# Per-channel circular convolution with group norm: 112 data rows spread over the partitions, moved in three strided transfers

## The diff under test

The 112 rows of data go to partitions that are spread over the tile. Even partitions (64 rows), partitions 1, 5, 9, ... (32 rows) and partitions 35, 39, ... 95 (16 rows) hold data; partitions 3 to 31 and 99 to 127 in steps of four hold zeros. Every load and every store of a half unit becomes three transfers, 64, 32 and 16 rows of 10,752 bytes, and both move 112 rows instead of 128 and 112. The zero rows are written once: units 0 and 1 load 32 rows with zeros among them as the third piece, ScalarE zeroes slots 2 and 3, and GpSimd slots 4 and 5; the loads of units 2 to 5 wait for that. The taps become 64 rows of 3,072 bytes instead of 64 of 2,688, go to the lower partitions, and are copied by VectorE to the upper ones. The bias is loaded as 128 rows from HBM instead of one broadcast row. The constant matrices are built by memsets alone.

```diff
+QUARTER = SIDE // 2
+LANES = ((4, 5, 6, 3), (0, 1, 2, 3))
+SHARED = 3
+SPARE_ROWS = ((3, QUARTER), (P - QUARTER + 3, P))
+PIECES = ((0, P, 2, 0), (1, P, 4, 64), (35, 99, 4, 96))
+WIDE = (3, P, 4)
+WIDE_ROWS = 32
+WIDE_SLOTS = (0, 1)
+def row_of(i):
+
+    q, g, j = i // QUARTER, i % QUARTER // 4, i % 4
+    return 8 * LANES[q][j] + g
...
                 if n >= XS:
-                    sp.wait_ge(out_stored[n % XS][h], 16 * (n // XS))
-                sp.dma_start(xt[:, n % XS, h, :], x[n, :, h, :]).then_inc(x_loaded[n % XS][h], 16)
+                    sp.wait_ge(out_stored[slot][h], 16 * len(PIECES) * (n // XS))
+                for a, b, step, row in PIECES[:2]:
+                    sp.dma_start(xt[a:b:step, slot, h, :], x[n, row:row + len(range(a, b, step)), h, :]
+                                 ).then_inc(x_loaded[slot][h], 16)
+                if n in WIDE_SLOTS:
+                    a, b, step = WIDE
+                    sp.dma_start(xt[a:b:step, slot, h, :], wide[n, :, h, :]).then_inc(x_loaded[slot][h], 16)
+                else:
+                    a, b, step, row = PIECES[2]
+                    sp.dma_start(xt[a:b:step, slot, h, :], x[n, row:DATA, h, :]).then_inc(x_loaded[slot][h], 16)
...
-                sp.dma_start(runs[SIDE:P, g % 2, BLOCK:BLOCK + RUN], taps[g]).then_inc(taps_loaded[g % 2], 16)
+                sp.dma_start(runs[0:SIDE, g % 2, 0:BLOCK], taps[g]).then_inc(taps_loaded[g % 2], 16)
...
-                sp.dma_start(out[u, :, h, :], xt[EDGE:EDGE + DATA, u % XS, h, :]).then_inc(out_stored[u % XS][h], 16)
+                for a, b, step, row in PIECES:
+                    sp.dma_start(out[u, row:row + len(range(a, b, step)), h, :], xt[a:b:step, u % XS, h, :]
+                                 ).then_inc(out_stored[u % XS][h], 16)
...
             for n in range(2, XS):
+                sp.wait_ge(slot_zeroed[n], 1)
...
+            nc.gpsimd.memset(xt[:, 4, :, :], 0.0).then_inc(slot_zeroed[4], 1)
...
             add_means(LEAD_COEF)
+            nc.gpsimd.memset(xt[:, 5, :, :], 0.0).then_inc(slot_zeroed[5], 1)
...
-                side = runs[SIDE:P, g % 2, BLOCK:BLOCK + RUN]
-                nc.vector.tensor_copy(runs[0:SIDE, g % 2, 0:RUN], side)
-                nc.vector.tensor_copy(runs[0:SIDE, g % 2, RUN:BLOCK], side[:, 0:BLOCK - RUN]).then_inc(taps_laid, 1)
+                src = runs[0:SIDE, g % 2, 0:BLOCK].rearrange("k (t j c) -> k t j c", j=4, c=CG)
+                dst = runs[SIDE:P, g % 2, BLOCK:TAPS].rearrange("k (t j c) -> k t j c", j=4, c=CG)
+                nc.vector.tensor_copy(dst[:, :, 0:SHARED, :], src[:, :, 0:SHARED, :])
+                nc.vector.tensor_copy(dst[:, 0:8, SHARED, :], src[:, 8:16, SHARED, :]).then_inc(taps_laid, 1)
...
+            for n in (2, 3):
+                nc.scalar.memzero(xt[:, n, :, :]).then_inc(slot_zeroed[n], 1)
             act.wait_ge(consts_set, 2)
```

More of the change, by code:

```diff
@@ L24 @@
 SIDE = P // PAR
-EDGE = SIDE - H
+QUARTER = SIDE // 2
+LANES = ((4, 5, 6, 3), (0, 1, 2, 3))
+SHARED = 3
+SPARE_ROWS = ((3, QUARTER), (P - QUARTER + 3, P))
 DATA = PAR * H
+PIECES = ((0, P, 2, 0), (1, P, 4, 64), (35, 99, 4, 96))
+WIDE = (3, P, 4)
+WIDE_ROWS = 32
+WIDE_SLOTS = (0, 1)
 BP = 8
@@ L38 @@
 BLOCK = SIDE * CG
-RUN = H * CG
 TAPS = PAR * BLOCK
@@ L52, with is_data, build @@
 ACT_CH = (1, 3, 5, 7, 9, 11)
+def row_of(i):
+    q, g, j = i // QUARTER, i % QUARTER // 4, i % 4
+    return 8 * LANES[q][j] + g
+def is_data(p):
+    return not (p % 4 == 3 and any(a <= p < b for a, b in SPARE_ROWS))
 def through(channels, u, c):
     return u * len(channels) + sum(k <= c for k in channels)
-def build(nc, x, taps, bias, out):
+def build(nc, x, wide, taps, bias, out):
     with ExitStack() as ctx:
@@ L97, in build @@
         p_var = psum("p_var", [P, 512])
+        slot_zeroed = [sem(f"slot_zeroed{s}") for s in range(XS)]
         x_loaded = [[sem(f"x_loaded{s}_{h}") for h in range(HALVES)] for s in range(XS)]
@@ L146, in load @@
                     return
+                slot = n % XS
                 if n >= XS:
-                    sp.wait_ge(out_stored[n % XS][h], 16 * (n // XS))
-                sp.dma_start(xt[:, n % XS, h, :], x[n, :, h, :]).then_inc(x_loaded[n % XS][h], 16)
+                    sp.wait_ge(out_stored[slot][h], 16 * len(PIECES) * (n // XS))
[8 more added lines that the diff above has]
+                    sp.dma_start(xt[a:b:step, slot, h, :], x[n, row:DATA, h, :]).then_inc(x_loaded[slot][h], 16)
             def load_taps(g):
-                sp.dma_start(runs[SIDE:P, g % 2, BLOCK:BLOCK + RUN], taps[g]).then_inc(taps_loaded[g % 2], 16)
+                sp.dma_start(runs[0:SIDE, g % 2, 0:BLOCK], taps[g]).then_inc(taps_loaded[g % 2], 16)
             def store(u, h):
@@ L166, in _ @@
             load_taps(0)
-            sp.dma_start(bias_all[:], bias.broadcast_to([P, C])).then_inc(bias_loaded, 16)
+            sp.dma_start(bias_all[:], bias).then_inc(bias_loaded, 16)
             for n in range(2, XS):
+                sp.wait_ge(slot_zeroed[n], 1)
                 for h in range(HALVES):
@@ L184, in _ @@
                 for h in range(HALVES):
-                    sp.wait_ge(out_stored[s][h], 16 * len(range(s, UNITS, XS)))
+                    sp.wait_ge(out_stored[s][h], 16 * len(PIECES) * len(range(s, UNITS, XS)))
         @block.gpsimd
@@ L193, in chained @@
                 pool.wait_ge(pool_link, next(link))
[L195 to L207, removed]
+            part = 1.0 / (H * SUBS // BP)
+            for m, value in ((neg_mean, -part), (avg, 1.0 / COUNT), (avg_dev, part)):
+                chained(nc.gpsimd.memset(m[:], 0.0))
+                for par in range(PAR):
+                    side = slice(par * SIDE, (par + 1) * SIDE)
+                    chained(nc.gpsimd.memset(m[side, side], value))
+                for a, b in SPARE_ROWS:
+                    chained(nc.gpsimd.memset(m[:, a:b:4], 0.0))
             nc.gpsimd.memset(three_halves[:], 1.5).then_inc(consts_set, 1)
             pool.wait_ge(consts_set, 2)
+            nc.gpsimd.memset(xt[:, 4, :, :], 0.0).then_inc(slot_zeroed[4], 1)
             def add_means(n):
@@ L278, in stats @@
                     if b == 0:
-                        dve.wait_ge(x_loaded[n % XS][h], 16 * (n // XS) + 16)
+                        dve.wait_ge(x_loaded[n % XS][h], 16 * len(PIECES) * (n // XS + 1))
                     ins = nc.vector.bn_stats(st[:, n % RS, h, b, :], xt[0:P, n % XS, h, b * ROW:(b + 1) * ROW])
@@ L452 @@
     x = np.asarray(x)
+    rows = np.array([row_of(p % SIDE) for a, b, step, _ in PIECES for p in range(a, b, step)])
+    sides = np.array([p // SIDE for a, b, step, _ in PIECES for p in range(a, b, step)])
     xs = x.reshape(PER_GROUP, BP, PAR, GROUPS, HALVES, CH, H, W).transpose(3, 0, 2, 6, 4, 1, 5, 7)
     xs = np.ascontiguousarray(xs).reshape(UNITS, PAR, H, HALVES, FREE)
-    padded = np.zeros((UNITS, P, HALVES, FREE), np.float32)
-    padded[:, EDGE:SIDE] = np.roll(xs[:, 0], -EDGE, axis=1)
-    padded[:, SIDE:SIDE + H] = xs[:, 1]
+    placed = xs[:, sides, rows]
+    held = [is_data(p) for p in range(*WIDE)]
+    wide = np.zeros((len(WIDE_SLOTS), WIDE_ROWS, HALVES, FREE), np.float32)
+    wide[:, held] = placed[list(WIDE_SLOTS), PIECES[2][3]:]
     w = np.asarray(L0_conv_weight).reshape(GROUPS, CG, H)
-    lag = (np.arange(SIDE)[:, None] - np.arange(H)[None, :]) % H
-    ws = np.ascontiguousarray(np.take(w, lag, axis=2).transpose(0, 2, 3, 1).reshape(GROUPS, SIDE, RUN))
-    bs = np.ascontiguousarray(np.asarray(L0_conv_bias).reshape(1, C))
+    side_rows = np.array([row_of(i) for i in range(SIDE)])
+    lag = (side_rows[:, None] - side_rows[None, :]) % H
+    ws = np.take(w, lag, axis=2).transpose(0, 2, 3, 1)
+    ws = np.where(np.array([is_data(i) for i in range(SIDE)])[:, None], ws, np.float32(0))
+    ws = np.ascontiguousarray(ws).reshape(GROUPS, SIDE, BLOCK)
+    bs = np.zeros((P, C), np.float32)
+    bs[[is_data(p) for p in range(P)]] = np.asarray(L0_conv_bias)
     nc = bacc.Bacc("TRN2", target_bir_lowering=False, num_devices=1)
-    arrays = {"x": padded, "taps": ws, "bias": bs}
+    arrays = {"x": placed, "wide": wide, "taps": ws, "bias": bs}
     aps = [nc.dram_tensor(k, a.shape, F32, kind="ExternalInput").ap() for k, a in arrays.items()]
@@ L472 @@
     got = run_bass_kernel_spmd(nc, [arrays], core_ids=[0]).results[0]["out"]
-    got = got.reshape(UNITS, PAR, H, HALVES, FREE)
-    got = np.stack([np.roll(got[:, 0], EDGE, axis=1), got[:, 1]], axis=1)
-    got = got.reshape(GROUPS, PER_GROUP, PAR, H, HALVES, BP, CH, W).transpose(1, 5, 2, 0, 4, 6, 3, 7)
+    y = np.empty((UNITS, PAR, H, HALVES, FREE), np.float32)
+    y[:, sides, rows] = got
+    got = y.reshape(GROUPS, PER_GROUP, PAR, H, HALVES, BP, CH, W).transpose(1, 5, 2, 0, 4, 6, 3, 7)
     return np.ascontiguousarray(got).reshape(B, C, H, W)
```

## What the kernel has to compute

```python
# x (32, 384, 56, 56), weight (384, 1, 56, 1), bias (384,), all float32
def _gn(v, G=32, eps=1e-5):
    B_, C_, H_, W_ = v.shape
    g = v.reshape(B_, G, C_ // G, H_, W_)
    m = jnp.mean(g, axis=(2, 3, 4), keepdims=True)
    s = jnp.var(g, axis=(2, 3, 4), keepdims=True)
    return ((g - m) / jnp.sqrt(s + eps)).reshape(v.shape)

def conv(x, weight, bias):           # depthwise, circular along H
    x_cat = jnp.concatenate([x, x[:, :, :-1, :]], axis=2)
    out = jax.lax.conv_general_dilated(x_cat, weight, window_strides=(1, 1), padding='VALID',
              dimension_numbers=('NCHW', 'OIHW', 'NCHW'), feature_group_count=x.shape[1])
    return out + bias[None, :, None, None]

x = x + conv(_gn(x), weight, bias)
```

## Where the time went without the edit

| | before |
|---|---|
| time, median of 3 runs | 850.24 us |
| profiled execution: its time / span | 844.72 us / 843.0 us |
| DMA queue q1, share of 16 engines | 98.9% |
| bytes read from and written to HBM | 181.86 MB, 154.14 MB |
| busy: PE, DVE, ACT, POOL | 705.4 (84%), 727.3 (86%), 662.6 (79%), 577.1 us (68%) |
| chain that ended last: DMA, DVE, ACT, POOL | 60%, 17%, 10%, 5% |
| VectorE idle waiting for a load of `xt` | 84.8 us |
| SyncE's load issues waiting for a store to land | 152.5 us |

### One profiled run, no edit

The page is one execution under the profiler, slowest core; times in us unless marked ns, Lnnn a source line. Parts: engine busy times, 40 slices in busy tenths (PEclk is TensorE's granted clock), DMA queues, the critical chain, the costliest instruction groups (busy, mean ns, idle before and its releaser), DMA issues.

```text
span 843.0 us, 8606 instructions
## 1 busy us (share of the span) xinstructions
PE 705.4 (84%) x1920; PEld 555.3 (66%) x1920; DVE 727.3 (86%) x1602; ACT 662.6 (79%) x1026; POOL 577.1 (68%) x1114
## 2 busy tenths in 40 slices
PE   0699888887898888878889888889888888888895
PEld 0477666665676666756667667667767666767684
DVE  7899877888888989888988889998899988889862
ACT  0799778787787777878778878888988877878893
POOL 3388667666676665766667766767766766766775
PEclk9999999999999999999999999999999999999999
DMA  9999999999999999999999999999999999999977
GB/s 347 413 350 397 406 407 407 417 424 415 400 389 398 403 412 402 391 393 402 401 413 415 415 417 427 423 418 419 417 422 425 419 414 415 414 406 416 407 249 247
DMA packets 37572, 336.57 MB, mean 399 GB/s; under 512 B 4624, under 2 KB 4752, under 8 KB 6800
## 3 DMA queue, kind: packets, MB, share of 16 engines
q1 hardware_dynamic: 37520, 336.02, 98.9%
HBM read 181.86 MB, written 154.14 MB: 399 GB/s over the span
## 4 chain that ended last, share of the span: by engine, by line
DMA 60%; DVE 17%; ACT 10%; POOL 5%; issue 5%; PE 1%; SPq 0%; POOLq 0%
DMA xt<-x 33%; DMA out<-xt 27%; DVE st L280 9%; ACT xn L355 7%; DVE xt L304 4%; ACT kept L364 3%; POOL xt L248 3%; PE conv L428 1%; DVE runs L289 1%; DVE runs L288 1%; POOL newt L240 0%; POOL rstd L241 0%; POOL newt L239 0%; POOL shift L242 0%; POOL newt L238 0%
## 5 line engine op out<-in xcount | busy, mean ns | idle before, releaser
L428 PE MATMUL conv<-xn,runs 128*128 128x448 f32 x1536 | 660.3, 572 | 66.0 <-ACT xn L355 50.3
L428 PEld LDWEIGHTS conv<-xn,runs 128*128 128x128 f32 x1536 | 511.4, 347 | 147.4 <-ACT xn L355 77.2
L280 DVE BATCH_NORM_STATS2 st<-xt 128x6 f32<-128x336 f32 x1024 | 451.7, 494 | 86.2 <-DMA xt<-x 84.8
L248 POOL TENSOR_TENSOR xt<-xt,kept 128x448 f32<-128x448 f32 x384 | 436.3, 1143 | 102.9 <-ACT kept L364 102.9
L355 ACT ACTIVATE xn<-xt,shift,rstd 128x672 f32<-128x672 f32 x512 | 462.6, 942 | 47.3 <-POOL shift L242 47.3
L304 DVE SCALAR_TENSOR_TENSOR xt<-conv,bias_all,xt 128x448 f32<-128x448 f32 x384 | 256.7, 669 | 17.9 <-PE conv L428 17.8
L364 ACT ACTIVATE kept<-conv,bias_all 128x448 f32<-128x448 f32 x384 | 233.3, 620 | 9.3 <-PE conv L428 8.7
L345 ACT ACTIVATE std<-var,eps 128x8 f32<-128x8 f32 x64 | 19.3, 301 | 98.1 <-DVE var L294 97.7
L404 PEld LDWEIGHTS p_mean<-msum,neg_mean 128*128 128x128 f32 x128 | 19.5, 191 | 95.8 <-POOL msum L217 81.5
L404 PE MATMUL p_mean<-msum,neg_mean 128*128 128x8 f32 x128 | 25.1, 269 | 60.8 <-POOL msum L217 60.8
L238 POOL TENSOR_TENSOR newt<-r 128x8 f32<-128x8 f32 x64 | 12.8, 200 | 63.4 <-DVE r L299 62.5
(11 more groups left out here) (31 smaller groups left out, 97.7 us busy)
## 6 DMA issues: line engine op xcount, KB each, us to landing
xt<-x SPq DMA_DIRECT2D x128, 1344.0 KB, 16.0
out<-xt SPq DMA_DIRECT2D x128, 1176.0 KB, 14.4
runs<-taps SPq DMA_DIRECT2D x32, 168.0 KB, 13.6
bias_all<-bias SPq DMA_DIRECT2D x1, 192.0 KB, 13.8
```

The source lines that it names most:

```text
L248: nc.gpsimd.tensor_tensor(cell, cell, kept_of(u, c), ALU.add).then_inc(pool_added, 1)
L280: ins = nc.vector.bn_stats(st[:, n % RS, h, b, :], xt[0:P, n % XS, h, b * ROW:(b + 1) * ROW])
L428: nc.tensor.matmul(bank(c), lay[:, :, c], channel_of(xn, u % NS, c), start=True, stop=True).then_inc(conv_ready, 1)
```

## A guess before measuring

Transfers were taken to bound the kernel from first load to last units. From 850 us, 41 us of saved bytes came off and 3 us for completions and 3 us for slot 5's zeroing were added: 815 us, range 788 to 848 us.

## On the chip

Change in run time: -5.8%.

The changed kernel takes 800.06 us (median of 12 runs, 798.15 to 802.37). The ratio to the kernel before is 0.9423, 95% interval 0.9398 to 0.9449, which is 49 us of the 850.24. The kernel before scatters from 844.72 to 871.86 over its 12 runs with a median of 861.8; the ratio compares only the fast runs of both kernels, so it shows a smaller gain than these two medians would. The profiled execution took 799.8 us, with a span of 798.0 us.

The account below looks back on a forecast made before the run.

Parts of the forecast that it names:

- That transfers bind and bytes are time: Whole kernel from first load to last units: net 20.5 MB less is 49 us at 416 GB/s, until another engine binds.
- That VectorE takes back 8 of the 49 us: Steady stretch, 400 to 800 us: VectorE would be 97% busy at 376 us; stretch put at 381, gain 41 us, not 49.
- 3 us for the late zeroing of slot 5: At the start: slot 5 zeroed only after the third unit's statistics, leaving queues short of work once, 3 us.
- 3 us for completions: 512 more transfers, three completions where there was one: guessed under 0.01 us each on a DMA engine, 3 us in all.
- the prediction's slower outcome: Pieces' ends leave bubbles on DMA engines: 0.14 us per extra transfer, 72 us against 49, 873 us; slower by over 2%: 0.11.
- That SyncE isn't the bound: SyncE's queue: issues at 0.32 to 0.35 us each, about 4 us in a unit of 13 us, so not the bound.
- an eighth of the load: Loads: an eighth of 128 loads of 1344 KB removed, 22.0 MB, counted as time at the transfer rate.

Follow-up runs that it names:

- the kernel of 1013.57 us: Kernel before, zero rows not loaded, loads and stores cut into pieces of 64, 32 and 16 neighbouring rows; profiled execution 1013.57 us, measured 998.72 us.

## Review

### Why the prediction was right

The forecast was 815 us, 788 to 848, faster, because the kernel is bound by its transfers. It measured 800.06 us, ratio 0.9423. The main cause is the 16 rows of zeros of each 128 that are no longer read, 20.5 MB of 336.6, on DMA engines that are busy throughout: with the zero rows loaded again and everything else as changed, the kernel took 848.02 us, and the 52 us by the ratios are what 21.3 MB take at that kernel's 411 GB/s.

- **That transfers bind and bytes are time.** Right. The gain lies wholly in the steady stretch between the first 100 us and the last 43 us (700 us to 655 us, 6.4%, for 6.1% fewer bytes), with the DMA share at 1.01 in both kernels. Leaving out 22.0 MB more of stores took the time to 755.11 us.
- **That VectorE takes back 8 of the 49 us.** This is the term that was mis-sized: nothing of it shows, and it is 8 of the 15 us between forecast and time. The step read 97% busy as a level that VectorE couldn't reach. With fewer stores it reached 296 of 300 us, in the changed kernel 326 of 355 us: what looked like waits of its program order were in the main waits for loads, 84.8 us before and 45.0 us after. VectorE also had 12 us less of copies, which the step left out. A busy share cannot be carried over to a shorter stretch as a limit before it is known what ends the idle time.
- **3 us for the late zeroing of slot 5.** The size is about right; the cause, as the trace reads, isn't. Between 40 and 60 us the DMA share is 0.77 where it was 0.97, and the rate 306 GB/s where it was 364: 1.2 MB less, some 3 us (an estimate from these rows). But the loads of slot 5, issued from 34.25 us on, after a wait of 12.4 us for GpSimd, came before the engines ran dry: their share stayed at 0.95 or more until 46 us. With fewer bytes to load, the six slots are full sooner, and the next loads wait for the first stores, here until 54.49 us (51.45 us before). The first 100 us hold as much work as before (195 matmuls, 192 before) with 1.7 MB less moved: a gain not had, and no loss.
- **3 us for completions.** With the zero rows loaded again, three pieces, spread and shorter copies together are worth 1.004 (0.9952 to 1.0127), in which a cost of pieces and a gain of evenness could cancel, so no run shows what the term costs the kernel. The trace does show 8192 more packets under 512 B (12816, 4624 before), 16 for each extra transfer, with a median of 9 ns; 512 of them on each DMA engine are some 4.6 us (an estimate), so the guess had the right size. No run shows the bubbles at the end of each piece on which the prediction's slower outcome, 873 us, rested: the DMA share stayed at 1.01.
- **That SyncE isn't the bound.** Right, but by less than was said: an issue took 0.59 us, not 0.32 to 0.35. Its 801 issues are some 473 us of 798 (an estimate). With the largest piece cut in two (256 more issues) SyncE had almost no wait left and the kernel took 834.77 us, ratio 0.9751. That is 0.11 to 0.14 us for each extra transfer, about the price in the prediction's slower outcome, but it came one piece further on and in the issuing queue, and the kernel stayed faster than the one before.
- **What the prediction did not see.** It priced a row less as an eighth of the load, wherever the rows lie. That holds only with the spread. The old layout with its zero rows left out, one transfer of 112 neighbouring rows, took 908.18 us, 882.31 at its fastest: same bytes as the change, 364 GB/s in place of 408. The same neighbouring rows in the change's three sizes took 998.72 us, 953.55 at its fastest. And the changed kernel with only its 16-row piece moved to the lower half of the partitions took 828.07 us, and 835.0 us with less work in VectorE as well. The spread doesn't bring the gain, since with the bytes kept it is worth nothing measurable; it is what lets fewer bytes become less time. The working of the prediction would have given the contiguous layout about the same time; that it held rests on a spread that it gave no part in the time.

By the Trainium skill, "SBUF — State Buffer", section on the DMA port swizzle, bits 2 to 4 and bit 6 of a partition's number choose one of 16 ports, so that partitions 0 to 63 reach only eight and are to move at about 218 GB/s, all 128 at 436. The runs agree: with nothing but loads on the queues, the pieces of 64 and 32 neighbouring rows ran at 217 GB/s, the transfer over all partitions at 428. By that map the change has seven rows on each port, the moved third piece eight and six, and the contiguous 112 rows eight on twelve ports and four on the other four.

The order of the times follows the evenness, but the fullest port doesn't give the sizes. With loads alone on the queues the moved piece fits it (360 GB/s, where seven eighths of the change's 422 are 369), and one transfer of 112 neighbouring rows doesn't: 266 GB/s, in the same kernel whose transfers of 128 rows ran at 428. A load of fewer rows took longer, and so the contiguous kernel got slower and not merely no faster; in the steady stretch, where loads and stores mix, the loss is smaller (364 against 408 GB/s). Why it runs so far below what the count on its fullest port allows stays open; how the seven rows of each DMA engine lie on the ports is a rival to the plain count, and no run here separates the two.

### What to carry to other kernels

On a kernel whose DMA engines are full, bytes taken out come back as time at the measured rate, but here only where the transfer kept its rows even over the SBUF ports; rows left out at the edges of a contiguous block cost more than they saved, while partitions in steps of two and four kept the rate. The loads alone at the start of a trace, before the first store, show the rate of a layout in a few rows. Cut a tile into as few transfers as the evenness allows, and count the issues: three for each load or store of a half unit fitted in the issuing queue here, four didn't.

### What the hardware showed that was not expected

- With nothing but loads on the queues and the DMA share at 1.01 to 1.03, neighbouring partitions in pieces of 64 and 32 moved 217 GB/s, 112 neighbouring partitions in one transfer 266, and strided loads of 64, 32 and 16 partitions 422. The changed kernel's steady stretch, loads and stores together, is at 408 to 414 GB/s.
- Moving 16 of 112 rows between halves, with packets and bytes the same, cost 4.1 to 4.4%; the DMA share stayed at 1.00, and the mean packet of 10,752 bytes took 432 and 437 ns in place of 419. A full DMA share tells that packets are under way, not how fast they go: it read 0.99 to 1.01 at 316 GB/s as at 411.
- An issue of a transfer by SyncE took 0.32 to 0.36 us where it stood alone in the steady stretch (medians of the stores and loads of the kernel before) and 0.53 to 0.60 us in a row of several; in the kernel before, the four at the start took 2.13 us together.
- In the kernel of 1013.57 us the granted clock of TensorE was 0.90 of full speed in the steady stretch, 1.00 in the faster kernels; TensorE waited most there. VectorE waited 259.5 us for loads in it and the DMA engines were full, so the loads and not the clock are the likely cause of its time; no run sets the clock apart.
